# Attention scores as full-array products over stacked high and low parts

**Trace summary.** One profiled execution on the slowest core, in us unless ns is written; L12 is line 12 of the kernel. 1 busy time (PEld: TensorE's weight loads), 2 busy tenths in 40 slices (PEclk: granted clock), 3 DMA queues, 4 the chain that ended last, 5 costly groups with the idle time before them and its releaser, 6 DMA issues. The chain is left out here.

```text
span 2304.4 us, 36925 instructions
## 1 busy us (share of the span) xinstructions
PE 1994.5 (87%) x12360; PEld 1190.9 (52%) x12360; DVE 1487.0 (65%) x3218; ACT 1245.1 (54%) x2953; POOL 1157.0 (50%) x949
## 2 busy tenths in 40 slices
PE   7999898999999898985676895899999999884798
PEld 3555555555555555552343784444444444332797
DVE  4348768686768768685963553666777676545466
ACT  5577676767667676661211342366666666451343
POOL 2007657473847657484574552323444343216587
PEclk9999999999999999997888997799999999896899
DMA  8314352625300000005023463222333221201675
GB/s 265 101 56 159 115 190 89 216 78 179 121 18 13 19 3 10 10 5 159 23 104 127 156 217 97 63 68 58 84 82 86 59 68 49 81 17 70 212 238 172
DMA packets 196724, 226.63 MB, mean 98 GB/s; under 512 B 24309, under 2 KB 168181, under 8 KB 196410
## 3 DMA queue, kind: packets, MB, share of 16 engines
q1 hardware_dynamic: 147290, 150.54, 21.4%
q0 software_dynamic: 14880, 38.86, 5.3%
q10 hardware_dynamic: 34368, 34.87, 4.5%
HBM read 97.92 MB, written 115.52 MB: 93 GB/s over the span
## 5 line engine op out<-in xcount | busy, mean ns | idle before, releaser
L2044 DVE TENSOR_REDUCE m_mx<-ps 128x2 f32<-128x1024 f32 x256 | 313.4, 1225 | 192.9 <-PE ps L1979 190.3
L735 DVE CUSTOM_DVE_ANT_0 pb<-ps,bias,snl 128x128 f32<-128x128 f32 (+3 forms) x512 | 260.4, 546 | 227.3 <-PE ps L580 226.3
L853 POOL TENSOR_TENSOR prod<-qs,kvs 128x1024 f32<-128x1024 f32 x120 | 283.8, 2394 | 163.4 <-issue 142.3
L2114 ACT ACTIVATE m_pt<-ps 128x1024 f32<-128x1024 f32 x256 | 261.5, 1024 | 171.6 <-PE ps L1987 163.1
L853 POOL TENSOR_TENSOR prod<-sc,kvs 128x1024 f32<-128x1024 f32 x120 | 280.5, 2371 | 98.4 <-ACT sc L971 85.8
L931 ACT ACTIVATE pb<-pb,mst 128x129 f32<-128x129 f32 (+3 forms) x512 | 283.5, 560 | 19.1 <-DVE mst L735 17.1
L580 PE MATMUL ps<-kz,qT 64*128 64x128 f32 (+3 forms) x1024 | 186.4, 442 | 0.0
L865 DVE TENSOR_REDUCE sc<-prod 128x64 f32<-128x1024 f32 x128 | 152.3, 1210 | 43.4 <-POOL prod L853 43.0
L591 PE MATMUL ps<-ident,pb 128*128 128x128 f32 x1280 | 179.4, 279 | 0.5 <-DVE mst L735 0.4
L946 ACT ACTIVATE ptb<-ps 128x384 f32<-128x384 f32 (+1 forms) x256 | 135.4, 545 | 67.4 <-PE ps L591 66.9
L591 PEld LDWEIGHTS ps<-ident,pb 128*128 128x128 f32 x1280 | 140.5, 142 | 55.9 <-issue 43.5
(11 more groups left out here) (331 smaller groups left out, 4293.9 us busy)
## 6 DMA issues: line engine op xcount, KB each, us to landing
xh_scratch<-zh SPq DMA_DIRECT2D x33, 1032.0 KB, 9.3
xe_scratch<-zh ACTq DMA_DIRECT2D x32, 1024.0 KB
hw_w<-in_w SPq DMA_DIRECT2D x47, 512.0 KB
ye_scratch<-e_ys SPq DMA_DIRECT2D x36, 256.0 KB
h_xs<-xh_scratch SPq DMA_DIRECT2D x39, 129.0 KB
xin<-in_x SPq DMA_DIRECT2D x8, 512.0 KB, 4.5
y_scratch<-e_y SPq DMA_DIRECT2D x8, 512.0 KB
m_x<-y_scratch SPq DMA_DIRECT2D x8, 512.0 KB
```

The lines of the kernel that those rows point to most:

```text
L735: dv.tensor_tensor_reduce(pb.ap[:, j, SEG[t]:SEG[t] + n], rS.of(("S", b, p, t, j)).ap[:, 0:n], k.bias[:, h, CAUSAL[t]:CAUSAL[t + 1]], -1.0 ...
L853: e.tensor_tensor(out, one, two, ALU.mult).then_inc(*k.c.did(*product_done(step, b, t, u)))
L2044: dv.tensor_reduce(x.ap[:, t, 64 * half:64 * half + 64].rearrange("p (i r) -> p i r", i=2)[:, :, 2], score_ring(k, b, g, t, half).of((b, g ...
L2114: ac.activation(p.ap[:, 2 * half:2 * half + 2, :], k.qE.of((b, g, kt, half)).ap, ACT.Exp).then_inc(*did("m_exp", b, g, kt, half))
```

**Starting point.**

| | before |
|---|---|
| median of 3 runs | 2274.4 us (2270.39 to 2276.45) |
| span of the profiled execution | 2304.4 us |
| third stage, exponentials from first to last | 1467.2 to 2081.3 us |
| PE busy | 1994.5 us (87%) |
| DVE busy | 1487.0 us (65%) |
| ACT busy | 1245.1 us (54%) |
| POOL busy | 1157.0 us (50%) |
| PE busy in 1900 to 1960 us | 58.33 of 60 us, granted clock 1.00 |

**Task.**

```python
def _mha(x, wi, bi, wo, bo):
    B, S, D = x.shape                 # 8, 512, 256
    hd = D // NHEAD                   # 16
    qkv = x @ wi.T + bi
    q, k, v = jnp.split(qkv, 3, axis=-1)
    q, k, v = (heads(q), heads(k), heads(v))
    scores = jnp.einsum('bhqd,bhkd->bhqk', q, k) / jnp.sqrt(jnp.asarray(hd, x.dtype))
    attn = jax.nn.softmax(scores, axis=-1)
    o = jnp.einsum('bhqk,bhkd->bhqd', attn, v)
    return o.transpose(0, 2, 1, 3).reshape(B, S, D) @ wo.T + bo
```

**Change tried.** Projected queries and keys of a group stand in 64 rows each instead of side by side. GpSimd makes the high part (a multiplication by one with an fp32r output) and the low part; eight DMAs of 64 rows put, for every head, high and low parts into 64-row tiles (`m_qs`, `m_ks`) so that one product of 64 rows sums all four combinations. Rows 64 to 66 hold a zero, the maxima's two parts, and ones with their signs; the maxima come there by one more DMA of eight rows. So a head and bank is one product of 67 rows (for the exponential) or 65 (for the maxima). The products for the exponential are issued first. ScalarE no longer makes the high part. The weights' columns and the tables of constants are laid out to suit.

```diff
+PAIR = (9, 17, 25, 33)
...
+    steps += [(SLOTS * (b - 1) + PAIR[g], [("p_pair", b, g)]) for g in range(G4)]
...
+    k.qkh = Ring([sb(f"m_hi{i}", [P, S], F32R) for i in range(2)])
+    k.qkl = Ring([sb(f"m_lo{i}", [P, S], F32R) for i in range(2)])
+    k.zq = Ring([sb(f"m_zq{i}", [P, S]) for i in range(2)])
+    cells = [(sb(f"m_qs{i}", [P, G4, S], F32R), sb(f"m_ks{i}", [P, G4, S], F32R)) for i in range(G4)]
+    k.sides = Ring([Cell(x) for x in cells])
...
-        elif step == "p_qk" and key[2]:
-            b, g, _ = key
-            qa, qb, kb = k.qa.of((b, g)), k.qb.of((b, g)), k.kb.of((b, g))
-            low, high = [slice(32 * j, 32 * j + 16) for j in range(4)], [slice(32 * j + 16, 32 * j + 32) for j in range(4)]
-            w.wait_ge(at("m_qkc", b, g, 1), at("m_kl", b, g), at("m_ql", b, g))
-            for j in range(4):
-                sp.dma_start(bits(kb)[low[j], :], bits(qa)[high[j], :]).then_inc(*did(f"d_kh{kb.i}", b, g, j))
-            for j in range(4):
-                sp.dma_start(bits(qb)[high[j], :], bits(qa)[low[j], :]).then_inc(*did(f"d_qh{qb.i}", b, g, j))
-            w.wait_ge(at(f"d_kh{kb.i}", b, g, 3))
-            for j in range(4):
-                sp.dma_start(bits(qa)[high[j], :], bits(qb)[low[j], :]).then_inc(*did(f"d_ql{qa.i}", b, g, j))
+        elif step == "p_pair":
+            b, g = key
+            c = k.sides.of((b, g))
+            (qs, ks), hi, lo = c.ap, k.qkh.of((b, g)).ap, k.qkl.of((b, g)).ap
+            w.wait_ge(at("m_hi", b, g), c.room)
+            for n, (side, j) in enumerate(((0, 0), (0, 2), (1, 0), (1, 1))):
+                sp.dma_start((qs, ks)[side][16 * j:16 * j + 16, :, :].bitcast(F32), bits(hi, side)).then_inc(*did(f"d_hi{c.i}", b, g, n))
+            w.wait_ge(at("m_lo", b, g))
+            for n, (side, j) in enumerate(((0, 1), (0, 3), (1, 2), (1, 3))):
+                sp.dma_start((qs, ks)[side][16 * j:16 * j + 16, :, :].bitcast(F32), bits(lo, side)).then_inc(*did(f"d_lo{c.i}", b, g, n))
+        elif step == "m_neg":
+            b, g = key
+            c = k.sides.of((b, g))
+            w.wait_ge(at("m_less", b, g))
+            sp.dma_start(c.ap[0][65:67, :, :].bitcast(F32), k.mM.of((b, g)).ap[0:8, :].bitcast(F32)).then_inc(*did(f"d_less{c.i}", b, g))
...
 def scores(k, pe, w, tops, turned):
 
 
-    did, last = k.c.did, {}
+    did = k.c.did
     for b, g, t, half in turned:
-        w.wait_ge(at("m_less", b, g), at("m_one", 0), k.qE.take((b, g, t, half), at("m_exp", b, g, t, half)).room)
-    for b, g, t, half in tops:
-        qa, qb, kb = k.qa.of((b, g)), k.qb.of((b, g)), k.kb.of((b, g))
-        m = score_ring(k, b, g, t, half).take((b, g, t, half), at("m_max", b, g, t, half))
-        w.wait_ge(at(f"d_kh{kb.i}", b, g, 3), at(f"d_qh{qb.i}", b, g, 3), at(f"d_ql{qa.i}", b, g, 3), m.room)
-    for p, ring in enumerate((k.qa, k.qb)):
-        for b, g, t, half in turned:
-            m, q, kb = k.qE.of((b, g, t, half)), ring.of((b, g)), k.kb.of((b, g))
-            for i in range(2):
-                j = 2 * half + i
-                pe.matmul(m.ap[:, i, :], band(kb.ap, j)[:, t * P:(t + 1) * P], band(q.ap, j), start=(p == 0), stop=False,
-                          tile_position=(32 * j, 0))
-        for b, g, t, half in tops:
-            m, q, kb = score_ring(k, b, g, t, half).of((b, g, t, half)), ring.of((b, g)), k.kb.of((b, g))
-            for i in range(2):
-                j = 2 * half + i
-                x = pe.matmul(m.ap[:, i, :], band(q.ap, j)[:, t * P:(t + 1) * P], band(kb.ap, j), start=(p == 0), stop=(p == 1),
-                              tile_position=(32 * j, 0))
-            if p:
-                x.then_inc(*did("m_S", b, g, t, half))
-    for b, g, t, half in turned:
-        m, less = k.qE.of((b, g, t, half)), k.mM.of((b, g))
+        c = k.sides.of((b, g))
+        m, (qs, ks) = k.qE.take((b, g, t, half), at("m_exp", b, g, t, half)), c.ap
+        w.wait_ge(at(f"d_less{c.i}", b, g), at("m_one", c.i), m.room)
         for i in range(2):
             j = 2 * half + i
-            x = pe.matmul(m.ap[:, i, :], band(k.mone, j), band(less.ap, j), start=False, stop=True, tile_position=(32 * j, 0))
+            x = pe.matmul(m.ap[:, i, :], ks[0:67, j, t * P:(t + 1) * P], qs[0:67, j, :], start=True, stop=True)
         x.then_inc(*did("m_ST", b, g, t, half))
-
-
-def bits(use):
-    return use.ap[:, :].bitcast(F32)
+    for b, g, t, half in tops:
+        c = k.sides.of((b, g))
+        m, (qs, ks) = score_ring(k, b, g, t, half).take((b, g, t, half), at("m_max", b, g, t, half)), c.ap
+        w.wait_ge(at(f"d_hi{c.i}", b, g, 3), at(f"d_lo{c.i}", b, g, 3), at("m_row64", c.i), at("m_one", c.i), m.room)
+        for i in range(2):
+            j = 2 * half + i
+            x = pe.matmul(m.ap[:, i, :], qs[0:65, j, t * P:(t + 1) * P], ks[0:65, j, :], start=True, stop=True)
+        x.then_inc(*did("m_S", b, g, t, half))
+
+
+def bits(tile, side):
+
+    return tile[64 * side:64 * side + 64, :].bitcast(F32)
...
+            for i in range(G4):
+                dv.memset(k.sides.cells[i].ap[0][64:65, :, :].bitcast(F32), 0.0).then_inc(*did("m_row64", i))
...
-            dv.tensor_reduce(x.ap[:, t, 64 * half:64 * half + 64].rearrange("p (i r) -> p i r", i=2)[:, :, 2],
+            dv.tensor_reduce(x.ap[:, t, 8 + 2 * half:10 + 2 * half],
...
-            ac.activation(k.mone[:, :], k.mbqk[:, G4 + 1:G4 + 2].broadcast_to([P, P]), ACT.Copy).then_inc(*did("m_one", 0))
+            for i in range(G4):
+                ac.activation(k.sides.cells[i].ap[1][64:67, :, :].rearrange("p j n -> p (j n)"),
+                              k.mbqk[64:67, G4 + 1:G4 + 2].broadcast_to([3, G4 * S]), ACT.Copy).then_inc(*did("m_one", i))
...
-            z, qa = k.zq.take((b, g), at("m_kl", b, g), at("m_ql", b, g)), k.qa.take((b, g), *scored(b, g))
+            z = k.zq.take((b, g), at("m_hi", b, g), at("m_lo", b, g))
             half = slice(h * D, (h + 1) * D)
-            w.wait_ge(at("m_qk", b, g, h), at("m_bq", 0), qa.room)
-            ac.activation(qa.ap[:, half], m, ACT.Identity, bias=k.mbq[:, g:g + 1], scale=k.mbqk[:, G4:G4 + 1]).then_inc(*did("m_qh", b, g, h))
-            w.wait_ge(z.room)
+            w.wait_ge(at("m_qk", b, g, h), at("m_bq", 0), z.room)
...
+            less = k.mM.take((b, g), at(f"d_less{k.sides.of((b, g)).i}", b, g))
             w.wait_ge(at("m_mT", b, g), less.room)
-            ac.activation(less.ap[:, :], one_bank(k.qM.of(("neg", b, g)).ap), ACT.Copy).then_inc(*did("m_less", b, g))
+            ac.activation(less.ap[0:8, :], one_bank(k.qM.of(("neg", b, g)).ap)[0:8, :], ACT.Copy).then_inc(*did("m_less", b, g))
...
-            z, qa = k.zq.of((b, g)), k.qa.of((b, g))
-            kb, qb = k.kb.take((b, g), *scored(b, g)), k.qb.take((b, g), *scored(b, g))
-            w.wait_ge(at("m_qkc", b, g, 1), at("m_qh", b, g, 1), kb.room)
-            po.tensor_tensor(kb.ap[:, :], z.ap[:, :], bits(qa), ALU.subtract).then_inc(*did("m_kl", b, g))
-            w.wait_ge(qb.room)
-            po.tensor_tensor(qb.ap[:, :], z.ap[:, :], bits(qa), ALU.subtract).then_inc(*did("m_ql", b, g))
+            z, i = k.zq.of((b, g)), k.sides.of((b, g)).i
+            hi, lo = k.qkh.take((b, g), at(f"d_hi{i}", b, g, 3)), k.qkl.take((b, g), at(f"d_lo{i}", b, g, 3))
+            w.wait_ge(at("m_qkc", b, g, 1), hi.room)
+            po.tensor_scalar(hi.ap[:, :], z.ap[:, :], 1.0, None, ALU.mult).then_inc(*did("m_hi", b, g))
+            w.wait_ge(at("m_hi", b, g), lo.room)
+            po.tensor_tensor(lo.ap[:, :], z.ap[:, :], hi.ap[:, :].bitcast(F32), ALU.subtract).then_inc(*did("m_lo", b, g))
...
+            w.wait_ge(at("m_lo", NB - 1, G4 - 1), [at(f"d_{x}{g}", NB - 1, g, 3) for x in ("hi", "lo") for g in (2, 3)])
```

More of the change, by code:

```diff
@@ L1753, in order_three @@
     out += [("m_fill",), ("p_turn", 0, 0), ("p_turn", 0, 1), ("p_x", 1)]
-    out += [("p_qk", 0, 0, 0), ("p_qk", 0, 0, 1), ("p_gather", 1, 0), ("p_qk", 0, 1, 0), ("p_qk", 0, 1, 1), ("p_gather", 1, 1)]
+    out += [("p_qk", 0, 0, 0), ("p_qk", 0, 0, 1), ("p_pair", 0, 0), ("p_gather", 1, 0), ("p_qk", 0, 1, 0), ("p_qk", 0, 1, 1)]
+    out += [("p_pair", 0, 1), ("p_gather", 1, 1)]
     out += [("p_v", 0, 0), ("p_v", 0, 1), ("m_banks",)] + period(-1)
@@ L1770, in setup_three @@
     k.myg = Ring([sb(f"m_yg{i}", [P, D]) for i in range(4)])
+    sb.pos += 4 * S * 4
     at_q = sb.pos
[L1772 to L1782, removed]
+    k.qkh = Ring([sb(f"m_hi{i}", [P, S], F32R) for i in range(2)])
+    k.qkl = Ring([sb(f"m_lo{i}", [P, S], F32R) for i in range(2)])
+    k.zq = Ring([sb(f"m_zq{i}", [P, S]) for i in range(2)])
+    sb.pos = at_q + 8 * S * 4
+    at_side = sb.pos
+    cells = [(sb(f"m_qs{i}", [P, G4, S], F32R), sb(f"m_ks{i}", [P, G4, S], F32R)) for i in range(G4)]
+    k.sides = Ring([Cell(x) for x in cells])
     at_v = sb.pos
@@ L1790, in setup_three @@
     k.mM = Ring([sb(f"m_M{i}", [P, S], F32R) for i in range(2)])
-    k.mone = sb("m_one", [P, P], F32R)
-    k.zq = Ring([sb("m_zq", [P, S])])
     at_p = sb.pos
```

(31 more changed lines are left out.)

**Effect.** Change in run time: -0.52%.

The changed kernel takes 2265.94 us (median of 7 runs, 2260.11 to 2272.38) against 2276.45 us of the kernel before (median of 7) on the same chips: a ratio of 0.9948, 95% interval 0.9932 to 0.9964, so 0.5% faster. The two profiled spans, 2304.4 and 2264.0 us, differ by more; about 20 us of that lie ahead of the changed stage, in code that is the same (the first product of the expert weights, L1313, starts at 1274.8 and at 1254.7 us). So the stage itself is compared.

The account below looks back on a forecast made before the run. The prediction took the exponential's loop to bound plain slots before and TensorE after, and TensorE alone to bound longer ones. Its sum, 8 x (14 x 0.05 - 18 x 0.12), about -12 us, gave 2263 us, 8 in 10 between 2228 and 2302.

Parts of the forecast that it names:

- The loop shrinks by about a pass: Attention loop: the two products the exponential needs come first, so its loop falls to some 1.85 us.
- A plain slot: Attention loop, scores and one other block, some 18 in 32: bound by TensorE after the change, about 1.97 us, 0.12 less.
- Four products, the block of scores: Score block: four full products in turn, 0.22 to 0.24 us each, take 0.88 to 1.0 us for 0.90.
- The slower way that the forecast named: Score blocks pay 0.1 us of switch at both ends; slots take 2.16 or 2.67 us; about +33 us, 2307 us; slower 0.30.
- Longer slots: Attention loop, slots with transposes besides, some 14 in 32, bound by TensorE alone at 2.47 us: some 0.05 us added each.
- Two slots, 4 us, are enough for the DMA of the maxima: Maxima's way through a DMA: about two slots, 4 us, are there, against 2.40 us for one set of copies.

**Why the prediction was right in its time and wrong in several of its terms.**

The main cause: the exponential of a slot can start after two score products instead of three passes, so the loop from exponential to exponential, through the one pair of banks, fell from 2.08 to 1.84 us. Half of the slots (those with a projection on TensorE behind the scores) last as long as that loop. Over six of the eight sequences they went from 198.5 to 174.2 us. That 24.3 us is partly given back: the other slots, with the value product, rose by 14.0 us in the same stretch, and 10.3 us remain, about the measured gain (2276.45 to 2265.94 us). That the loop is the cause was shown by making it longer again: with the maxima products first and the exponential's wait ahead of all four products, the slots with a projection took 2.30 us and the kernel 2310.82 us, more than the kernel before, though TensorE has the same four products a slot as in the changed kernel. With these products in the same order and the wait behind the maxima products, the slots with a projection took 1.71 us and the kernel 2272.95 us.

- *The loop shrinks by about a pass, to 1.85 us.* Right: 1.84 us, made of 1.02 us of exponential, 0.77 us of products and 0.05 us between.
- *A plain slot (scores and one other block, no transposes) is then bound by TensorE, at 1.97 us, 0.12 less.* This term was mis-sized, and for most slots the limit was the wrong one. Of the 18 plain slots of a sequence 16 have a projection; they are bound by the loop still, at 1.84 us, and gained 0.24 us each, twice what was put down. The two with the value product alone are bound by TensorE and got no faster (2.09 to 2.11 us).
- *Four products, the block of scores, take 0.88 to 1.0 us for 0.90.* Low: the block lasts 1.03 us ahead of a projection and 1.12 us ahead of the value product, in the medians of the loop. It was partly made good where the block is entered: from the start of four transposes to the scores it took 0.59 us before and 0.41 us after. The slower way that the forecast named, 0.1 us of a switch at both ends of each block and 2.67 us for a longer slot, did not come: the slots with transposes of the outputs went from 2.48 to 2.53 us.
- *Longer slots cost 0.05 us more.* Right for most (0.05 to 0.06 us, medians); with the transposes of the maxima 0.10 us.
- *Two slots, 4 us, are enough for the DMA of the maxima.* This failed. It leaned on a set of copies that took 2.40 us, but that row of the profile is the time in which SyncE issued four DMAs, each of which landed about 2.0 us after its own issue. In the changed kernel a product that waited for the maxima's DMA started 5.4 us after that DMA was issued. From 1520 to 1920 us TensorE waited for it 7 times, 6.4 us in all, and the longest wait, 1.96 us, was followed by 17 us at the lower clock of 1.2 GHz, which cost another 7.6 us. A second trace of the changed kernel showed the same wait and the same stretch.

So by the slots' medians the loop gained 17.6 us in six sequences, 2.9 us a sequence where the forecast had 1.5, and what the slots took beyond their medians, waits and slow stretches above all, rose from 18.4 to 25.7 us and took 7.3 us of it. The two misses nearly cancel, and that is luck: a forecast of 12 us met 10.5.

The DMA of the maxima was late because of the copies that the change made larger. The copies put 64 rows into 16 partitions each. The DMA queue moved 39.06 MB in 400 us of the loop and held the engines for 62.0% of it, against 23.63 MB and 21.4% before. With the low parts copied for the first sequence only, the time fell to 2247.31 us, 18 us under the changed kernel, and the waits for the maxima's DMA to 1.1 us; no slot's median changed by more than 0.02 us. Without the maxima's DMA itself the kernel took 2263.73 us, not clear of the changed kernel's time: a load of rows was then late instead, GpSimd stood 10.32 us behind it, and TensorE waited 9.2 us for the maxima that GpSimd splits. The packets of the copies, 2 KB each, took 246 ns in the changed kernel, 133 GB/s over all sixteen engines. The Trainium skill, "SBUF — State Buffer", section "Door 1: The DMA port swizzle (why `[64,N]` ≈ `[32,N]`)", has partitions 0 to 15 reach four of the sixteen ports, with 104 GB/s measured at 1 MiB; the 133 GB/s here are of that size, somewhat above it. But the smaller copies of the kernel before wrote 16 partitions each as well, and their packets took 136 ns, 240 GB/s, so the partitions that one copy writes do not explain the slower packets alone. What does, the number of copies, their bytes or the ports that they share, was not tried.

The slow stretch stood behind the longest wait in both traces of the changed kernel. The length of a wait alone does not decide it: with the maxima products first a wait of 1.67 us had such a stretch behind it and one of 1.78 us had none; with all waits in front two short stretches followed waits of 1.11 us, and the kernel before had three waits of 1.11 us in a row, from 1541 to 1551 us, with the granted clock at 1.00. What else decides it stays open. The Trainium skill, "TensorE: Matmul & The Clock Gate", section "HAM oscillation — how this bites in real kernels", says that a product which waits for a DMA can find TensorE's clock halved when it goes on. The trace agrees: granted clock 1.00 up to the wait of 1.96 us, 0.51 behind it.

**What to carry to other kernels.**

When one buffer is written and read in turn, follow its loop (reader, handover, writers up to the last that the reader needs) and compare it with the engine's work in each kind of slot: only slots that the loop binds gain from a shorter one, down to the time that the engine's own work takes there. Here slots with a projection gained the whole 0.24 us, and slots with the value product alone, bound by the same loop before, gained nothing. Check where a wait stands in the issue order, since work issued ahead of it is not in the loop. And price what the new layout asks of the DMA engines, by the time that its packets take as well as by bytes; a small DMA on the path, or a load that an in-order engine waits for, can land late behind them, and a long wait of TensorE may cost more in clock than in time.

**What the runs showed of the hardware.**

- Into a block of products in 32-row tiles TensorE needed 0.59 us from the start of four transposes, into full-array products of 65 and 67 rows 0.41 us.
- In the queue of the SBUF to SBUF copies a packet of 2 KB took 136 ns with copies of 32 KB (23.63 MB in the queue in 400 us), 246 ns with copies of 128 KB into 16 partitions (39.06 MB) and 197 ns with half of those left out (27.91 MB); the queue held 21.4%, 62.0% and 33.3% of the engines' time.
- A single wait of TensorE of 1.96 us, in a loop that kept it busy otherwise, was followed by 17 us at a granted clock of 0.51; a wait of 2.26 us in another run by 10 us at 0.50. One of 1.78 us in a third run had no such stretch behind it, and waits of 1.11 us had short ones in one run and none in another.
